# A six-block network kernel: load merged into the state-space preparation, a recurrence with fewer limits and logarithms, a quantised stage unrolled with its norm split over engines

## Time and profile before

| stretch of the span, us | what runs | to read with it |
|---|---|---|
| 0 to 40 | load phase | statistics begin at 7.91, when the first quarter of x is there, and end at 34.1 |
| 46 to 87.8 | preparing loop | 5.1 us per 8 blocks; the dt product waits for its weights, issued at 40.40 |
| 87.9 to 93.4 | softplus over all tokens | then the first tile of the main pipeline |
| 1039 to 1375 | recurrence | L1630, once per tile, runs from 1060.1 to 1355.0: 9.5 us per tile |
| 1375.6 to 1414.2 | norm, weights, first maximum | ScalarE L1750 24.84 from 1376.93; sigmoid's Exp at 1401.68; then 16 reductions of L1865, 9.91 |
| 1414.2 to 1518 | first loop of the quantised phase | 12.66 us per pair |
| 1520 to 1591 | second loop and stores | 7.53 us per pair, last add to x over at 1587.15 |

### The profile page before, as it was taken

How to read it: one execution, slowest core, us unless ns; L and a number is a source line. 1 busy time by engine, 2 the same in 40 slices (tenths; PEclk the granted TensorE clock), 3 DMA queues, 4 the chain that set the end, 5 groups by cost and what they waited for, 6 DMA issues and landing times. The chain is left out here.

```text
span 1591.1 us, 31337 instructions
## 1 busy us (share of the span) xinstructions
PE 1241.6 (78%) x10843; PEld 954.9 (60%) x10843; DVE 1263.3 (79%) x3527; ACT 876.6 (55%) x1803; POOL 582.3 (37%) x790
## 2 busy tenths in 40 slices
PE   0889999999996999985577878749999999525423
PEld 0857778878874777763465656627777777412213
DVE  6569999999983999983446455359999999569986
ACT  0646666656653555541344535458999999544423
POOL 3015454554542555540001011146666666100013
PEclk9989999999997999995578778859999999756655
DMA  4100000000001000004000000000000000000002
GB/s 110 30 1 2 2 2 1 2 2 1 1 2 43 23 21 22 21 1 162 1 2 2 2 2 2 2 14 14 15 14 14 14 14 14 14 0 0 0 27 79
DMA packets 30253, 27.67 MB, mean 17 GB/s; under 512 B 3837, under 2 KB 27296, under 8 KB 30115
## 3 DMA queue, kind: packets, MB, share of 16 engines
q1 hardware_dynamic: 27728, 23.70, 5.1%
q10 hardware_dynamic: 2386, 2.15, 0.4%
HBM read 21.65 MB, written 4.19 MB: 16 GB/s over the span
## 5 line engine op out<-in xcount | busy, mean ns | idle before, releaser
L1038 POOL TENSOR_TENSOR g_var_eps<-g_mv,g_eps 128x8 f32<-128x8 f32 x8 | 1.6, 205 | 284.3 <-DVE g_mv L1289 284.3
L620 DVE SCALAR_TENSOR_TENSOR a_cv<-a_pad,a_convh,a_th 128x256 f32<-128x256 f32 x128 | 76.3, 618 | 2.8 <-ACT a_th L404 2.6
L518 PEld LDWEIGHTS a_p<-a_xdt,a_mix 64*64 64x64 f32 x2048 | 62.5, 135 | 26.0 <-issue 26.0
L1539 PE MATMUL d_p<-d_hc,e_gate_up 128*128 128x256 f32 x256 | 70.2, 397 | 1.8 <-ACT d_hc L1490 0.8
L330 POOL TENSOR_TENSOR a_xdt<-a_xt,a_edt 128x448 f32<-128x448 f32 x32 | 31.0, 970 | 110.5 <-ACT a_xt L418 110.5
L1555 PE MATMUL d_p<-e_down,d_mm 128*128 128x128 f32 x512 | 70.4, 280 | 1.3 <-DVE d_mm L1639 1.3
L1546 PE MATMUL d_p<-d_hc,e_gate_up 128*128 128x256 f32 x256 | 69.5, 394 | 0.1
L492 PE MATMUL a_p<-a_mix,a_after 128*128 128x512 f32 x128 | 68.5, 617 | 0.8 <-ACT a_mix L410 0.8
L518 PE MATMUL a_p<-a_xdt,a_mix 64*64 64x28 f32 x2048 | 65.9, 217 | 2.3 <-POOL a_xdt L330 2.3
L1299 DVE TENSOR_SCALAR c_chosen<-c_p 128x512 f32<-128x512 f32 x32 | 39.7, 1265 | 34.9 <-PE c_p L1140 34.9
L639 DVE TENSOR_TENSOR a_mix<-a_mix,a_gm 128x512 f32<-128x512 f32 x64 | 65.4, 1064 | 1.1
(11 more groups left out here) (293 smaller groups left out, 4313.0 us busy)
## 6 DMA issues: line engine op xcount, KB each, us to landing
b_ctxT<-in_ctxT SPq DMA_DIRECT2D x32, 128.0 KB, 2.0
c_f<-in_f SPq DMA_DIRECT2D x4, 1024.0 KB, 12.7
d_ctxT<-in_ctxT SPq DMA_DIRECT2D x32, 128.0 KB, 2.0
out_x<-g_X SPq DMA_DIRECT2D x16, 256.0 KB, 2.3
a_w_in<-in_w_in SPq DMA_DIRECT2D x1, 516.0 KB
c_result<-in_wvT ACTq DMA_DIRECT2D x1, 512.0 KB, 5.2
c_result<-in_wout ACTq DMA_DIRECT2D x1, 512.0 KB, 7.3
e_gate_up<-in_gate_up SPq DMA_DIRECT2D x1, 512.0 KB, 5.7
```

The lines of the kernel that those rows point to most:

```text
L518: ins = pe.matmul(flat(lo[:, :, :])[rows, at:at + HP], mix[rows, h, j, q, :], xdt[rows, h, j, HP * q:HP * q + HP], start=True, stop=True)
L620: dve.scalar_tensor_tensor(dst[:, h, c, :].rearrange("p (b s) -> p b s", b=BPT), pad[:, h, c, :, q:q + SEQ], convh[:, c, q:q + 1], src[:, ...
L1539: ins = pe.matmul(flat(half(lo, c)), gu[:, 2 * n + c, :], hc[:, h, 1, :], start=True, stop=True)
```

```diff
+    FIRST = {"st": 0, "ag": 100, "ve": 140, "rs": 175, "sh": 290, "xnd": 300, "xna": 320, "T": 420, "cp": 480,
+             "dtm": 560, "dti": 640}
+            for q in range(8):                                                        # sync
+                sp.dma_start(G.X[:, 8 * q:8 * q + 8, :], x_view[:, 8 * q:8 * q + 8, :]).then_inc(s_xin[q], 16)
+                if k == FIRST["xna"]:                                                 # scalar
+                    for j in range(1, GROUP):
+                        ins = act.activation(xn[:, g % RING, j, :], G.X[:, n, :], ACT.Identity, scale=rstd[:, n:n + 1],
+                                             bias=shift[:, n:n + 1])
+                if k == FIRST["cp"]:
+                    act.activation(xnT[:, g * GROUP * P:(g + 1) * GROUP * P], flat(pb[h][0][:, :, :]),
+                                   ACT.Copy).then_inc(s_xnT, 1)
+            pe.wait_ge(s_ident, 16)                                                   # tensor
             pe.wait_ge(s_first, 32)
+                    for j in range(GROUP):
+                        ins = pe.transpose(pb[h][0][:, j, :], xn[:, g % RING, j, :], G.ident[:, :])
+                        ins = pe.matmul(pb[h][1][:, j, 0:H], xnT[:, P * n:P * n + P], w_in[:, 4 * DI:],
+                                        start=True, stop=True)
...
-                    dve.tensor_scalar(lg[:, h, :], l1[:, h, :], GUARD, None, ALU.min).then_inc(s_lg, 1)
-                    dve.tensor_scalar(lg[:, h, :], cs[:, h, :], GUARD, None, ALU.min).then_inc(s_low, 1)
-                    act.activation(l2[:, h, :], less[:, h, :], ACT.Ln, bias=two[:, :]).then_inc(s_l2, 1)
-                    act.activation(l3[:, h, :], less[:, h, :], ACT.Ln).then_inc(s_l3, 1)
-                    pool.tensor_tensor(l2[:, h, :], l2[:, h, :], l3[:, h, :], ALU.add).then_inc(s_rest, 1)
-                    pool.tensor_scalar(less[:, h, :], e[:, h, :], -1.0, 1e-12, ALU.add, ALU.max).then_inc(s_less, 1)
+                    pool.tensor_tensor(less[:, h, :], e[:, h, :], e[:, h, :], ALU.mult).then_inc(s_less, 1)
+                    pool.tensor_scalar(less[:, h, :], less[:, h, :], -1.0, LESS_GUARD, ALU.add, ALU.max).then_inc(s_prod, 1)
+                    act.activation(l2[:, h, :], less[:, h, :], ACT.Ln, scale=2.0 ** -SHRINK).then_inc(s_l2, 1)
-                        ins = dve.tensor_scalar(xr[:, h, j, :], G.X[:, s, :], G.mv[:, s, 0:1], r12[:, s:s + 1],
-                                                ALU.subtract, ALU.mult)
+                        ins = act.activation(xr[:, h, j, :], G.X[:, n, :], ACT.Identity, scale=r12[:, n:n + 1],
+                                             bias=shift[:, n:n + 1])
...
+    AT = {"round": 0, "clip": 40, "qT": 66, "xq": 130, "g0": 164, "g1": 200, "s0": 212, "g2": 236, "s1": 246,
+          "h0": 250, "s2": 280, "h1": 284, "h2": 318, "peak": 360}
+    DOWN = {"ract": 0, "rdve": 60, "clip": 165, "cast": 260, "down": 405, "scale": 610, "sum": 680}
+    pg = [[m.ps(f"g{c}{k}", [P, SUBS, P]) for k in range(2)] for c in range(NC_)]
-            dve.memset(hid[KC[2]:, 2, :], 0.0).then_inc(s_am0, 1)
+                if k == AT["round"]:                                                  # scalar
+                    act.activation(q32[:, t % 2, :], wide(norm[:, t * SUBS:t * SUBS + SUBS, :]), ACT.Identity,
+                                   scale=sinv[:, 0:1], bias=magic[:, :]).then_inc(s_round, 1)
+                    if k == AT[f"s{c}"]:
+                        act.activation(silu[:, c, :], flat(pg[c][0][:, :, :]), ACT.Silu,
+                                       scale=gs[:, c:c + 1]).then_inc(s_silu[c], 1)
+                    if k == AT[f"g{c}"]:                                              # tensor
+                        need(pe, s_hid[c], t)
+                if k == AT["clip"]:                                                   # vector
+                    dve.tensor_scalar(q32[:, t % 2, :], q32[:, t % 2, :], HIGH, LOW, ALU.min, ALU.max).then_inc(s_clp, 1)
+                    if k == AT[f"h{c}"]:
+                        dve.scalar_tensor_tensor(hid[:, t, c, :], silu[:, c, :], us[:, c:c + 1],
+                                                 flat(pg[c][1][:, :, :]), ALU.mult, ALU.mult).then_inc(s_hid[c], 1)
+                if k == AT["peak"]:
+                    dve.tensor_reduce(hmax[:, t:t + 1], wide(hid[:, t, :, :]), AX.X, ALU.max,
+                                      apply_absolute_value=True).then_inc(s_peak, 1)
+                if k == DOWN["rdve"] and not on_act(t):
+                    dve.tensor_scalar(y2[t % DEEP], wide(hid[:, t, :, :]), sinv[:, 1:2], MAGIC,
+                                      ALU.mult, ALU.add).then_inc(s_rdve, 1)
```

More of the change, by code:

```diff
@@ L67, in walk, with weave @@
     round_of(ROUNDS, False, True)
-def weave(lag, at, step):
+def weave(lag, at, step, tiles=NTILE):
     last = max(at.values())
     due = set(at.values())
-    for now in range((NTILE - 1) * lag + last + 1):
-        for t in range(max(0, (now - last + lag - 1) // lag), min(NTILE, now // lag + 1)):
+    for now in range((tiles - 1) * lag + last + 1):
+        for t in range(max(0, (now - last + lag - 1) // lag), min(tiles, now // lag + 1)):
             if now - t * lag in due:
@@ L155, in stats_of_tile @@
     dve.tensor_scalar(mv[:, bass.ds(t * SUBS, SUBS), :], mvt, 0.0, None, ALU.add).then_inc(s_mv, 1)
[L158 to L242, removed]
@@ L294, in ssd_phase @@
         s_eps, s_rstd = m.sem("eps"), m.sem("rstd")
-        s_xn, s_T, s_xnT, s_keep, s_dtm, s_rdt = (m.sem(n) for n in ("xn", "T", "xnT", "keep", "dtm", "rdt"))
+        s_xin = [m.sem(f"xin{q}") for q in range(8)]
+        s_ident, s_rows, s_split = m.sem("ident"), m.sem("rows"), m.sem("split")
+        s_exp, s_st0, s_mv0, s_eps0, s_rs0, s_sh = (m.sem(n) for n in ("exponent", "st0", "mv0", "eps0", "rs0", "sh"))
+        s_xnd, s_xna, s_T, s_xnT, s_dtm, s_rdt = (m.sem(n) for n in ("xnd", "xna", "T", "xnT", "dtm", "rdt"))
         s_ym2, s_ydp = m.sem("ym2"), m.sem("ydp")
@@ L366, in _, with first @@
                 act.dma_start(dst[:, :, :], d[n]).then_inc(s_w, 16)
[L367 to L377, removed]
+            for dst, n in ((G.ctrl, "controller"), (G.tie, "tie"), (G.ebias, "ffn_bias")):
+                act.dma_start(dst[:, :], d[n]).then_inc(G.s_expert, 16)
+            def first(k, g, h):
+                if k == FIRST["xna"]:
+                    act.wait_ge(s_sh, g + 1)
+                    need(act, s_T, g - RING + 1)
+                    for j in range(1, GROUP):
+                        n = g * GROUP + j
+                        ins = act.activation(xn[:, g % RING, j, :], G.X[:, n, :], ACT.Identity, scale=rstd[:, n:n + 1],
+                                             bias=shift[:, n:n + 1])
+                    ins.then_inc(s_xna, 1)
+                if k == FIRST["cp"]:
+                    act.wait_ge(s_T, g + 1)
+                    act.activation(xnT[:, g * GROUP * P:(g + 1) * GROUP * P], flat(pb[h][0][:, :, :]),
+                                   ACT.Copy).then_inc(s_xnT, 1)
+            weave(LAG, FIRST, first, GROUPS)
             act.wait_ge(s_w, 16 * NW)
@@ L567, in _, with first @@
-            dve.sem_inc(s_rdt, WAYS)
-            norms(0)
-            with dve.Fori(1, ROUNDS) as i:
-                norms(i)
-                dt_inputs(i - 1)
-            dt_inputs(ROUNDS - 1)
+            def first(k, g, h):
+                subs = slice(g * GROUP, g * GROUP + GROUP)
+                if k == FIRST["st"]:
+                    dve.wait_ge(s_xin[g // 2], 16)
+                    for j in range(GROUP):
+                        ins = dve.bn_stats(st0[:, g, j, :], G.X[:, g * GROUP + j, :])
+                    ins.then_inc(s_st0, 1)
+                if k == FIRST["ag"]:
+                    dve.wait_ge(s_st0, g + 1)
+                    for j in range(GROUP):
+                        ins = dve.bn_aggr(G.mv[:, g * GROUP + j, :], st0[:, g, j, :])
+                    ins.then_inc(s_mv0, 1)
+                if k == FIRST["sh"]:
+                    dve.wait_ge(s_rs0, g + 1)
+                    dve.scalar_tensor_tensor(shift[:, subs], G.mv[:, subs, 0], -1.0, rstd[:, subs],
+                                             ALU.mult, ALU.mult).then_inc(s_sh, 1)
+                if k == FIRST["xnd"]:
+                    dve.wait_ge(s_rs0, g + 1)
+                    need(dve, s_T, g - RING + 1)
+                    n = g * GROUP
+                    dve.tensor_scalar(xn[:, g % RING, 0, :], G.X[:, n, :], G.mv[:, n, 0:1], rstd[:, n:n + 1],
+                                      ALU.subtract, ALU.mult).then_inc(s_xnd, 1)
+                if k == FIRST["dti"]:
+                    if g == 0:
+                        dve.wait_ge(s_first, 32)
+                    dve.wait_ge(s_dtm, g + 1)
+                    dve.tensor_tensor(rdt[:, subs, :], pb[h][1][:, :, 0:H], spread(dtb[:, :], [P, GROUP, H]),
+                                      ALU.add).then_inc(s_rdt, 1)
@@ L1395, in _ @@
```

(162 more changed lines are left out.)

270 lines of the change are left out of this document (135 added, 135 removed), and 11 rows, old and new, of the table AT.

## The result

The kernel after takes 1494.21 us (median of 4, 1492.41 to 1497.53), the one before on the same chip 1594.2 us (1593.3 to 1597.92): ratio 0.9371, 95% interval 0.9348 to 0.9394, 100 us faster. The forecast was 1495. The profiled execution took 1492.41 us, its span is 1490.6 us.

A forecast was written before the change was run, and what follows sets the result against it. Full engines were taken as limits: TensorE in the preparation, VectorE in the recurrence (then TensorE's 9.1 us per tile) and in the quantised loops. Savings of 33 + 9 + 9 + 27 + 22 = 100 us gave 1495 us, range 1465 to 1522.

The forecast's parts named there:

- First loop: First quantised loop: without the `(th + 1) *` and the rounding, 4.4 us per tile, 77 us with filling, 27 us less.
- serial chain of 8 us: Sign of a slower end: woven quantised loops at about 8 us per tile cost 256 us, not 177; chance of slower 0.02.
- Preparation: Preparing loop: TensorE starts earlier, 34 us less, minus perhaps 1 us for the bias split; 33 in the sum.
- about 41 us of TensorE remain: Preparing loop: transposes and dt products stay, but TensorE starts at 11 to 12 us instead of 47 and ends at 54.
- The split of the bias: Bias split, now inside the main pipeline: perhaps 1 us of cost against the preparation's 34 us gain.
- Recurrence: Recurrence: VectorE loses 1.4 us per tile in all; 9.3 us per tile taken, 7 us over 32 tiles and 2 at the ends.
- TensorE's 9.1 us per tile stay: Recurrence: TensorE still needs 9.1 us per tile and ScalarE rises to about the same, so 9.3 us was taken.
- Norm and first maximum: Start of quantised phase: ScalarE's norm falls from 24.84 to about 15.5 us, 9.91 us of reductions still follow; 9 us less.
- Second loop: Second quantised loop: engines overlapped, roundings at 952 ns, VectorE 2.3 us per tile, 51 us in all, 22 us less.

## Why the prediction was right, and where its terms were not

**The main cause.** The kernel went from 1594.2 to 1494.2 us because in every stretch that was changed the work that set its length was taken off the engine that was full there, was started earlier, or was overlapped. The largest share is the first quantised loop, 32.2 us: Silu on ScalarE replaced Tanh and the multiplication by `(th + 1)`, which had kept VectorE busy for 31.4 us. With that multiplication alone put back into the changed kernel, the loop became 33.9 us longer (107.8 against 73.9) and the kernel took 1525.95 us. While VectorE keeps that work, unrolling and weaving the loop and giving its first rounding to ScalarE show no gain: with the multiplication back it was 1.5 us longer than before the change. The other four stages gave 20.8, 18.6, 10.6 and 18.4 us. Of these, only the move of a norm off VectorE in the recurrence was undone in a run; the earlier start of the preparation, the split norm and the overlap of the second loop are read from the two traces.

**First loop: right, a little too careful.** The forecast was 27 us, from 4.4 us of VectorE work per tile. Measured are about 4.2, as VectorE's timeline in that loop of the kernel after shows (start, duration, then the instruction):

```profile
1405.95 1.75 DVE L1916 TENSOR_REDUCE f_hmax<-f_hid 128x1 f32<-128x1536 f32 x1
1407.62 0.42 DVE L1907 TENSOR_SCALAR f_q<-f_q 128x512 f32<-128x512 f32 x1
1407.96 2.06 DVE L1911 SCALAR_TENSOR_TENSOR f_hid<-f_silu,f_us,f_g 128x512 f32<-128x512 f32 x3
1410.15 1.75 DVE L1916 TENSOR_REDUCE f_hmax<-f_hid 128x1 f32<-128x1536 f32 x1
```

From one L1916 to the next are 1410.15 - 1405.95 = 4.20 us. The forecast's sum of means was too long because neighbouring instructions overlap a little: the three L1911 take 2.06 us together, not 3 x 741 ns = 2.22. The prediction feared that each tile would run as a serial chain of 8 us; it did not: VectorE is busy 65.25 of 72.49 us.

**Preparation: the step that failed is "about 41 us of TensorE remain", end at 54.** The prediction moved TensorE's 41 us of transposes and dt products forward as they were. TensorE started at 10.65 us, about as forecast (11 to 12), but ended at 67: it was taken to stay full. In the new order each group's products stood directly behind the transposes of the same group, and so waited 0.69 us for ScalarE's copy: transposes (1.09), copy (0.60) and products (1.87) one after the other took 3.51 us per group, 16 x 3.51 = 56 us. With three numbers of the table of offsets changed, so that the next group's transposes fill the wait and ScalarE makes that group's norms ahead of the copy, a group took 2.47 us, the last dt input lay at 52.1 and TensorE was busy 29.98 of 30 us; the kernel took 1479.4 us where the one before, on that chip, took 1589.24. The forecast was right about the limit and wrong that this schedule reaches it. The split of the bias, put at perhaps 1 us, shows no cost: from the last dt input to the recurrence are 951.3 us before and 951.1 after. But the same code took 948.8 to 952.7 us there in the runs that left it unedited, so 1 us would not stand out.

**Recurrence: the step that failed is "TensorE's 9.1 us per tile stay".** The prediction used TensorE's busy share as a floor and stopped at 9.3 us per tile. VectorE was the limit before (60.00 of 60 us busy). The same matmuls, at the same granted clock of 1.00, went from 57.35 of 60 us busy at 9.51 us per tile (57.35 / 60 x 9.51 = 9.09 per tile) to 56.48 of 60 at a steady 8.87 (8.35 per tile), as two neighbouring adds of x in the kernel after show:

```profile
1176.70 0.41 DVE L1608 TENSOR_TENSOR d_x<-d_xl,d_p 128x256 f32<-128x256 f32 x1
1185.57 0.41 DVE L1608 TENSOR_TENSOR d_x<-d_xl,d_p 128x256 f32<-128x256 f32 x1
```

So part of what the records call busy was not needed work. The Trainium skill says, in "Perfetto Trace Analysis", section "Identifying the Most-Contended Engine", that the busy percentage of matmuls is not a good measure of how near TensorE is to its limit. This trace agrees, by 0.74 us per tile. The reason given there, that pipelined matmuls look smaller in a trace, points the other way: here they had looked larger than they needed to be. The full engine is now ScalarE, 59.62 of 60, about two table loads of 1283 ns per tile among it; that ScalarE sets the 8.87 us is read from this share and was not tested by a run. It, too, was put too high: at about 9.1 us per tile, where 59.62 / 60 x 8.87 = 8.81 are enough. Putting the recurrence's first norm alone back on VectorE made VectorE the full engine again (59.56 of 60), the tile 9.27 us against 8.94 on average, and the recurrence 8.7 us longer (326.9 against 318.2; counted from the first tile's add of x, 10.1). The move of the norm is thus worth 9 to 10 us of the 18.6. The rest goes with the dropped limits, the single logarithm and the recurrence's new table of offsets, which had no run of their own.

**Norm and first maximum: right.** 10.6 us against 9: ScalarE's norms fell from 24.84 to 15.5 us, and the 16 reductions still follow.

**Second loop: mechanism right, two terms mis-sized, one against the other.** The forecast's 51 us are 16 tiles of 2.3 us and 14 us for filling, drain and stores. Measured are 16 x 2.94 = 47 us and 7 us, together 53.9: the loop came within 4 us because one error hid most of the other. VectorE's work per tile was put at 2.3 us, with the clip and the rounding at 952 ns. Measured are 2.94: 1460 for the clip, 11/16 of 1161 for the rounding (ScalarE does the other five), 680 for the product. Clip and rounding lengthen only where they begin inside one of GpSimd's adds to x; a clip that begins 0.16 us ahead of an add takes 0.94 us. With the adds left out the clip averaged 960 and the rounding 1012 ns, the tile took 2.2 us and the stage 42.8 us instead of 53.9; the kernel took 1486.58 us against 1495.04 on the same chip. The prediction took the clip's 952 ns from a loop in which adds and clips alternated, and overlapping them was itself the change.

**Right by chance as to the total.** The preparation gave 12 us too little and the second loop 4, the recurrence gave 10 too much, the first loop 5 and the norm 1.6: these cancel to under a microsecond. The side and the rough size came from the mechanism; the closeness was luck.

## What to carry to other kernels

When work leaves a full engine, look for the next limit by each engine's own instructions; a high busy share of pipelined matmuls is no floor. When an engine is to run full in a woven loop, check its order: a product directly behind the transposes that feed it costs the copy between them once a group, and an instruction of the next group put there costs nothing. A mean duration measured where two engines take turns is not the mean once they overlap: price VectorE's work beside GpSimd's by itself.

## What the hardware showed that was not expected

**VectorE and GpSimd shut each other out, for whole instructions.** The timeline of the kernel after, in the second loop:

```profile
1452.18 1.01 DVE L1929 TENSOR_SCALAR f_norm<-f_hid,f_sinv 128x1536 f32<-128x1536 f32 x1
1452.34 1.98 POOL L1740 TENSOR_TENSOR g_X<-g_X,f_norm 128x512 f32<-128x512 f32 x1 [1.50 <-DVE f_norm L1940]
...
1453.22 1.92 DVE L1936 TENSOR_SCALAR f_norm<-f_norm 128x1536 f32<-128x1536 f32 x1
```

VectorE's rounding began first and took its undisturbed 1.01 us. GpSimd's add began inside it and took 1.98 instead of the 1.27 that it averaged before. The clip began inside the add and took 1.92 instead of the 0.96 that it averages with the adds left out: it ended at 1455.14, 0.82 us after the add's end. Who starts second waits, as the records show it, until the first is done, and its recorded duration contains the wait. The Trainium skill has this in "SBUF — State Buffer", section "Who interferes with whom": VectorE in a two-port performance mode and GpSimd contend for a shared port pair under an exclusive lock that is held for the whole instruction. The three rows agree with it. Not every VectorE instruction is caught so: before the change the adds ran beside VectorE's roundings of 1.8 us each and still averaged 1266 ns, and VectorE's product takes 0.68 us inside an add as it does without one.

**The same norms, three times as long.** VectorE's 8 norms in the quantised phase, beside GpSimd's own 16, took 8.57 us after the change, about 1.1 us each, where a norm of the same shape takes 0.34 us in the preparing loop. That GpSimd is the reason here too is likely, but no run left its norms out. It stayed off the path there, since ScalarE's 40 norms ended later.

**A late start from a change near the end.** With the adds of the second loop left out, near the end of the program, GpSimd's first tensor instruction began at 11.21 and 11.26 us in two runs, after 10.3 us of "issue", against 6.83 in the kernel after; 3.6 us of that reached the path through the last dt input. The cause stays open.
